# A GRU evaluated at a guessed path: a new order of the evaluation and of the linear steps, one product moved to GpSimd, no decay in the second pass

**Profiler page.** The page is one execution under the profiler, slowest core; times in us unless marked ns, Lnnn a source line. Parts: engine busy times, 40 slices in busy tenths (PEclk is TensorE's granted clock), DMA queues, the critical chain, the costliest instruction groups (busy, mean ns, idle before and its releaser), DMA issues. The chain is left out here.

```text
span 338.9 us, 8085 instructions; the slowest of 8 cores (332.9 to 338.9 us)
## 1 busy us (share of the span) xinstructions
PE 257.6 (76%) x3143; PEld 179.2 (53%) x3143; DVE 240.1 (71%) x687; ACT 168.5 (50%) x471; POOL 117.0 (35%) x190
## 2 busy tenths in 40 slices
PE   2589578677978769943887788749797797897886
PEld 2434456555666646832766566525354444443575
DVE  3558687887788684779666676617869889685574
ACT  3636355566475453563111122215487587688631
POOL 3487985000000000000500255400346679787500
PEclk9979785998599796985799899989898989799999
DMA  5993000000000000000000000000000000000001
GB/s 121 299 284 93 1 4 2 2 2 3 0 5 3 2 0 2 2 0 1 2 2 2 3 3 2 2 8 0 0 2 0 2 0 1 2 1 0 2 2 31
DMA packets 7647, 7.54 MB, mean 22 GB/s; under 512 B 2358, under 2 KB 6134, under 8 KB 7606
## 3 DMA queue, kind: packets, MB, share of 16 engines
q1 hardware_dynamic: 6768, 6.20, 6.5%
q10 hardware_dynamic: 838, 0.79, 0.8%
HBM read 6.73 MB, written 0.26 MB: 21 GB/s over the span
## 5 line engine op out<-in xcount | busy, mean ns | idle before, releaser
L1291 POOL TENSOR_TENSOR probs_lo<-probs,probs_hi 128x512 f16<-128x512 f32 (+3 forms) x48 | 44.0, 924 | 42.3 <-ACT probs_hi L1352 41.0
L1420 DVE TENSOR_REDUCE peak<-att_bank 128x1 f32<-128x512 f32 (+3 forms) x48 | 25.4, 548 | 10.4 <-PE att_bank L1591 8.9
L557 ACT ACTIVATE off<-gru_bank 128x128 f16<-128x128 f32 x32 | 8.9, 277 | 46.1 <-PE gru_bank L1041 43.1
L1351 ACT ACTIVATE probs<-att_bank 128x512 f32<-128x512 f32 (+3 forms) x48 | 23.7, 494 | 12.9 <-PE att_bank L1618 8.4
L939 PE MATMUL gru_bank<-zeros,w_hi 128*128 128x64 f16 x378 | 25.8, 204 | 0.0
L932 PE MATMUL gru_bank<-rh_hi,w_hi 128*128 128x64 f16 x156 | 12.5, 208 | 16.2 <-DVE rh_hi L767 12.2
L1352 ACT ACTIVATE probs_hi<-att_bank 128x512 f16<-128x512 f32 (+3 forms) x48 | 23.6, 492 | 0.0
L932 PE MATMUL gru_bank<-t_hi,w_hi 128*128 128x64 f16 x312 | 17.8, 206 | 5.0 <-DVE t_hi L782 2.6
L1588 PE MATMUL att_bank<-k_a,q_a 67*128 67x512 f16 (+3 forms) x48 | 16.5, 355 | 6.1 <-DVE peak L1420 5.7
L573 ACT ACTIVATE gru_bank<-gru_bank 128x128 f32<-128x128 f32 x39 | 10.2, 262 | 20.9 <-PE gru_bank L932 20.9
L939 PEld LDWEIGHTS gru_bank<-zeros,w_hi 128*128 128x128 f16 x378 | 20.1, 106 | 0.5
(11 more groups left out here) (314 smaller groups left out, 874.0 us busy)
## 6 DMA issues: line engine op xcount, KB each, us to landing
xT<-in_xT SPq DMA_DIRECT2D x2, 512.0 KB, 7.1
wo_raw<-in_woT SPq DMA_DIRECT2D x2, 512.0 KB, 9.2
w_raw<-in_W ACTq DMA_DIRECT2D x1, 512.0 KB, 9.9
w_raw<-in_W SPq DMA_DIRECT2D x1, 512.0 KB, 11.5
wq_raw<-in_wqT SPq DMA_DIRECT2D x1, 512.0 KB, 10.3
w_raw<-in_w1T SPq DMA_DIRECT2D x1, 512.0 KB, 9.1
w_raw<-in_w2T SPq DMA_DIRECT2D x1, 512.0 KB, 11.0
w_raw<-in_U ACTq DMA_DIRECT2D x1, 256.0 KB, 12.5
```

What stands on the lines that cost most here:

```text
L1291: G.tensor_tensor(tile_view(probs_lo[r], t), tile_view(probs[r], t), tile_view(probs_hi[r], t), ALU.subtract).then_inc(probs_split, 1)
L1351: A(tile_view(probs[r], t), tile, ACT.Exp, scale=SCORE_SCALE)
L1420: V.tensor_reduce(peak[:, c, g, qb:qb + 1], m_bank[turns.index(("max", i)) % 2][:, 0:max_width(i)], AX.X, ALU.max).then_inc(peak_done, 1)
```

**Timings so far.**

| what | value |
| --- | --- |
| time, median of 3 runs | 339.78 us (338.41 to 341.26) |
| the profiled execution: time / span of its slowest core | 341.76 us / 338.9 us |
| spans of the 8 cores | 332.9 to 338.9 us |
| 128 to 161 us, about the evaluation: TensorE, VectorE, ScalarE busy | 23.42, 24.07, 15.85 us of 33.00 |
| granted TensorE clock there | 0.76 |
| 161 to 190 us, about the first linear pass: TensorE, VectorE, GpSimd busy | 23.17, 19.68, 4.34 us of 29.00 |
| 190 to 219 us, about the second linear pass: the same | 23.38, 19.87, 14.83 us of 29.00 |
| granted TensorE clock in the two | 0.94 |

**Task.**

```python
def _L0_cond_ref(x, h0, W, W_b, U, U_b):          # x: (2, 1024, 256), h0: (2, 256)
    def step(h, xt):
        gi = sigmoid(concat([xt, h]) @ W + W_b)    # r, u
        r, u = gi[:, :units], gi[:, units:]
        c = tanh(concat([xt, r * h]) @ U + U_b)
        h_new = u * h + (1.0 - u) * c
        return h_new, h_new
    _, hs = lax.scan(step, h0, swapaxes(x, 0, 1))
    return swapaxes(hs, 0, 1)
...
x = x + attention(_L0_cond_ref(x, cond_1024, ...), ...)
x = x + mixture_of_experts(conditioning(x, cond_1024, ...), ...)
```

**Modification.** Five things change. In `evaluate`, TensorE takes the sums in the order r, c of the round before, u, inputs of c, where it took r, u, inputs of c, c. ScalarE follows: r, tanh of the round before, the fp16 copy of `rh_at`, the square, then the two sigmoids of u. On VectorE the four differences of neighbouring path steps are taken once, in the first round, into `rest`; `more_c` is gone, and `rest` is `u_less` plus that difference, with `u_less` now (u - 1)(h - c). In a linear step TensorE takes the products of `off` for u ahead of those of `off_rh` for c, and the product `off_u` = `off` x `u_at` is made by GpSimd. The second plain pass no longer updates `decay`; the scans behind it use that of the first.

```diff
@@ GpSimd
+        def carry(number, l):
+            pool.wait_ge(off_set, STEPS * number + l + 1)
+            G.tensor_tensor(off_u[:, :, :], off[:, :, :], u_at[:, :, l, :], ALU.mult).then_inc(off_u_set, 1)
...
         def history_from_path():
-            pool.wait_ge(path_set, 1 + STEPS)
-            pool.wait_ge(off_r_set, 1)
             step(G.memset(miss_sq[:, :, :, :], 0.0))
             for q in range(STEPS):
+                carry(0, q)
+                if q == 0:
+                    pool.wait_ge(path_set, 1 + STEPS)
                 last = G.tensor_copy(kept.hist_hi[:, :, :, q, :], in_blocks(path[:, :, q + 1, :]))
...
-            for q in range(STEPS - 1):
-                pool.wait_ge(off_kept, q + 1)
-                step(G.tensor_tensor(in_blocks(off_sq[:, :, :]), kept.hist_lo[:, :, :, q, :], kept.hist_lo[:, :, :, q, :], ALU.mult))
-                step(G.tensor_tensor(miss_sq[:, 1, :, :], miss_sq[:, 1, :, :], off_sq[:, :, :], ALU.add))
+            for q in range(STEPS):
+                carry(1, q)
+                if q:
+                    pool.wait_ge(off_kept, q)
+                    step(G.tensor_tensor(in_blocks(off_sq[:, :, :]), kept.hist_lo[:, :, :, q - 1, :], kept.hist_lo[:, :, :, q - 1, :], ALU.mult))
+                    step(G.tensor_tensor(miss_sq[:, 1, :, :], miss_sq[:, 1, :, :], off_sq[:, :, :], ALU.add))
@@ ScalarE, evaluate
                     A(quad(r_at, n), four_sums(r_bank, n), ACT.Sigmoid, scale=1 / WSCALE).then_inc(r4_set, 1)
+                if 1 <= n <= QUADS:
+                    act.wait_ge(c4_sum, n)
+                    A(quad(c_at, n - 1), four_sums(c_bank, n - 1), ACT.Tanh, scale=1 / WSCALE).then_inc(c4_set, 1)
+                if n < QUADS:
+                    act.wait_ge(rh4_set, n + 1)
+                    A(quad(rh_hi_at, n), rh_at[n % 2][:, :, :, :], ACT.Copy).then_inc(rh4_hi_set, 1)
...
+                if n < QUADS:
                     act.wait_ge(u4_sum, n + 1)
                     A(quad(u_not_at, n), ...); A(quad(u_at, n), ...).then_inc(u4_set, 1)
@@ VectorE, evaluate
+                if n == 0:
+                    for m in range(QUADS):
+                        V.tensor_tensor(quad(rest, m), quad(path, m), path[:, :, QUAD * m + 1:QUAD * (m + 1) + 1, :], ALU.subtract).then_inc(back_set, 1)
...
-                    V.tensor_tensor(more_c[:, :, :, :], quad(c_at, m), after, ALU.subtract).then_inc(more_set, 1)
...
-                    V.tensor_tensor(u_less[:, :, :, :], quad(u_at, m), less_c[:, :, :, :], ALU.mult).then_inc(u_less_set, 1)
+                    V.scalar_tensor_tensor(out=u_less[:, :, :, :], in0=quad(u_at, m), scalar=1.0, in1=less_c[:, :, :, :], op0=ALU.subtract, op1=ALU.mult).then_inc(u_less_set, 1)
...
-                    V.tensor_tensor(rest[m % 2][:, :, :, :], u_less[:, :, :, :], more_c[:, :, :, :], ALU.add).then_inc(rest_set, 1)
-                    V.scalar_tensor_tensor(out=quad(by_u, m), in0=quad(u_at, m), scalar=1.0, in1=u_less[:, :, :, :], op0=ALU.subtract, op1=ALU.mult).then_inc(by_set, 1)
+                    V.tensor_tensor(quad(rest, m), u_less[:, :, :, :], quad(rest, m), ALU.add).then_inc(rest_set, 1)
+                    V.tensor_tensor(quad(by_u, m), quad(u_at, m), u_less[:, :, :, :], ALU.mult).then_inc(by_set, 1)
@@ VectorE, linear_pass
                 V.tensor_tensor(off_r[:, :, :], off[:, :, :], r_at[:, :, l, :], ALU.mult).then_inc(off_r_set, 1)
-                V.tensor_tensor(off_u[:, :, :], off[:, :, :], u_at[:, :, l, :], ALU.mult).then_inc(off_u_set, 1)
@@ VectorE, the plain passes
-            steps(starts[i], False, path_too=(i == 1))
+            steps(starts[i], False, with_decay=(i == 0), path_too=(i == 1))
@@ TensorE, evaluate
                     four_inputs(r_bank, n, R)
-                    four_products(r_bank, n, R, quad(path, n), (w_hi, w_lo)).then_inc(r4_sum, 1)
-                    four_inputs(u_bank, n, U)
-                    four_products(u_bank, n, U, quad(path, n), (w_hi, w_lo)).then_inc(u4_sum, 1)
+                    four_products(r_bank, n, R, quad(path, n), both).then_inc(r4_sum, 1)
                 if n:
-                    if n >= 3:
-                        pe.wait_ge(c4_set, n - 2)
-                    four_inputs(c_bank, n - 1, C)
                     pe.wait_ge(rh4_hi_set, n)
...
+                if n < QUADS:
+                    if n >= 2:
+                        pe.wait_ge(u4_set, n - 1)
+                        pe.wait_ge(c4_set, n - 1)
+                    four_inputs(u_bank, n, U)
+                    four_products(u_bank, n, U, quad(path, n), both).then_inc(u4_sum, 1)
+                    four_inputs(c_bank, n, C)
@@ TensorE, linear_pass
+                pe.wait_ge(off_set, done + l + 1)
+                products(u_bank, l, U, off, (w_hi,), fresh).then_inc(off_u_sum, 1)
                 pe.wait_ge(off_rh_set, done + l + 1)
                 products(c_bank, l, C, off_rh, (w_hi,), fresh)
-                pe.wait_ge(off_set, done + l + 1)
-                products(u_bank, l, U, off, (w_hi,), fresh).then_inc(off_u_sum, 1)
```

More of the change, by code:

```diff
@@ L185, in gru_phase @@
     r_at, u_at, c_at = sb("r_at", steps_wide), sb("u_at", steps_wide), sb("c_at", steps_wide)
-    u_not_at, c_sq_at, rh_hi_at = sb("u_not_at", steps_wide, F16), sb("c_sq_at", steps_wide, F16), sb("rh_hi_at", steps_wide, F16)
+    u_not_at, rh_hi_at = sb("u_not_at", steps_wide, F16), sb("rh_hi_at", steps_wide, F16)
     by_r, by_u, by_c = sb("by_r", steps_wide, F16), sb("by_u", steps_wide, F16), sb("by_c", steps_wide, F16)
@@ L189, in gru_phase @@
     rh_at, rh_lo_at = [sb(f"rh_at{i}", four) for i in range(2)], [sb(f"rh_lo_at{i}", four, F16) for i in range(2)]
-    less_c, more_c, u_less, rest = sb("less_c", four), sb("more_c", four), sb("u_less", four), [sb(f"rest{i}", four) for i in range(2)]
+    less_c, u_less, rest = sb("less_c", four), sb("u_less", four), sb("rest", steps_wide)
     banks = [ctx.enter_context(nc.psum_tensor(f"gru_bank{i}", [P, 512], F32)) for i in range(8)]
@@ L220, in gru_phase @@
         "r4_sum", "u4_sum", "c4_sum", "r4_set", "u4_set", "c4_set", "c_sq_set"))
-    rh4_set, rh4_hi_set, rh4_lo_set, less_set, more_set, u_less_set, rest_set, rest_up_set, by_set = (sem(name) for name in (
-        "rh4_set", "rh4_hi_set", "rh4_lo_set", "less_set", "more_set", "u_less_set", "rest_set", "rest_up_set", "by_set"))
+    rh4_set, rh4_hi_set, rh4_lo_set, less_set, back_set, u_less_set, rest_set, rest_up_set, by_set = (sem(name) for name in (
+        "rh4_set", "rh4_hi_set", "rh4_lo_set", "less_set", "back_set", "u_less_set", "rest_set", "rest_up_set", "by_set"))
     off_start_set, off_sum, off_r_sum, off_u_sum, off_c_sum = (sem(name) for name in (
@@ L536, in evaluate @@
                     A(quad(r_at, n), four_sums(r_bank, n), ACT.Sigmoid, scale=1 / WSCALE).then_inc(r4_set, 1)
+                if 1 <= n <= QUADS:
[4 more added lines that the diff above has]
+                    A(quad(rh_hi_at, n), rh_at[n % 2][:, :, :, :], ACT.Copy).then_inc(rh4_hi_set, 1)
+                if 1 <= n <= QUADS:
+                    act.wait_ge(c4_set, n)
+                    A(quad(by_c, n - 1), quad(c_at, n - 1), ACT.Square).then_inc(c_sq_set, 1)
+                if n < QUADS:
                     act.wait_ge(u4_sum, n + 1)
@@ L539, in evaluate @@
                     A(quad(u_at, n), four_sums(u_bank, n), ACT.Sigmoid, scale=1 / WSCALE).then_inc(u4_set, 1)
[L540 to L546, removed]
                 if n >= 2:
@@ L549, in evaluate @@
                     first = QUAD * (n - 2) + 1
-                    A(rest_up[:, :, first:first + QUAD, :], rest[n % 2][:, :, :, :], ACT.Copy, scale=UP).then_inc(rest_up_set, 1)
+                    A(rest_up[:, :, first:first + QUAD, :], quad(rest, n - 2), ACT.Copy, scale=UP).then_inc(rest_up_set, 1)
         def linear_pass(number):
@@ L673, in evaluate @@
         def evaluate():
+            dve.wait_ge(path_set, 1 + STEPS)
+            dve.wait_ge(r4_set, 1)
             for n in range(QUADS + 1):
@@ L678, in evaluate @@
                     V.tensor_tensor(rh_at[n % 2][:, :, :, :], quad(r_at, n), quad(path, n), ALU.mult).then_inc(rh4_set, 1)
+                if n == 0:
+                    for m in range(QUADS):
+                        V.tensor_tensor(quad(rest, m), quad(path, m), path[:, :, QUAD * m + 1:QUAD * (m + 1) + 1, :], ALU.subtract).then_inc(back_set, 1)
                 if n:
-                    m, after = n - 1, path[:, :, QUAD * (n - 1) + 1:QUAD * n + 1, :]
+                    m = n - 1
                     dve.wait_ge(c4_set, n)
@@ L683, in evaluate @@
                         dve.wait_ge(by_set, 3 * m)
+                        dve.wait_ge(rest_set, m)
                     V.tensor_tensor(less_c[:, :, :, :], quad(path, m), quad(c_at, m), ALU.subtract).then_inc(less_set, 1)
-                    V.tensor_tensor(more_c[:, :, :, :], quad(c_at, m), after, ALU.subtract).then_inc(more_set, 1)
                 if n < QUADS:
@@ L690, in evaluate @@
                     dve.wait_ge(less_set, n)
```

(31 more changed lines are left out.)

**Outcome.** Change in run time: -2.6%.

The changed kernel takes 332.02 us (median of 4 runs, 329.61 to 333.05) beside 339.96 us before (338.41 to 341.26). The ratio is 0.9744, 95% interval 0.9697 to 0.9791: faster by 2.6%, or 8.7 us (0.0256 x 339.96); the two medians differ by 7.9 us, and the interval is 7.1 to 10.3 us. Ratios in this document are over fast runs alone (in a slow run the cores of one die show a lower granted clock and take longer), medians over all runs, so the two need not agree.

A forecast was written before the change was run, and what follows sets the result against it. VectorE was taken to set the evaluation's rounds, and nothing to run beside the evaluation and linear passes. From 339.8 us, 6 for the evaluation and 3.2 for the linear steps left 330.6 us, 326.5 to 335 in 8 cases of 10.

The forecast's parts named there:

- 3.2 had been forecast: Linear passes: a gain of 0.1 us for each of 32 steps, 3.2 us.
- VectorE sets the round: Evaluation: VectorE sets the 6.69 us round, nine operations every 0.61 us making 5.5, plus a 1.18 us wait for tanh.
- The wait came from the order of ScalarE's list: Evaluation: ScalarE makes the tanh behind rh_hi_at, itself behind VectorE's work; with tanh first the 1.18 us wait should go.
- the forecast operation of 0.6: Evaluation: more_c leaves the round for VectorE's idle time at the start, leaving eight operations, 4.9 us.
- the 6 us: Evaluation: 1.8 us saved in each of three rounds and 0.6 in the last, about 6 us in all.
- a forecast 0.10: Linear step: 0.1 us saved in each, off_c starting some 0.13 us earlier.
- the product `off_u` being gone from VectorE: Linear step: with this and off first, off_c starts some 0.13 us earlier; GpSimd's product comes just as TensorE wants it.
- dropping VectorE's update of `decay`: Second plain pass: counted as nothing, since the update fills a time in which VectorE waits for ScalarE.
- The forecast way to a slower kernel: Evaluation, linear passes: TensorE's lower clock costs two rounds 3.7 us each, late off_u eats linear gain; about 345 us; slower 0.04.

**Why the prediction was right.**

The prediction was 330.6 us; the kernel takes 332.02. By the ratio it is 8.7 us faster than before, by the medians 7.9, where 9.2 had been forecast. The main cause is the evaluation, where VectorE no longer waits 1.18 us for a tanh in two of the rounds and has one operation fewer in each: in the median of the eight cores it went from 31.6 to 25.8 us, 5.8 us less. With the new evaluation alone it took 26.3 us and the kernel was 4.6 us faster (interval 3.2 to 6.0). The linear passes gave 3.0 us (60.4 to 57.5), where 3.2 had been forecast.

That VectorE sets the round, with nine operations 0.61 us apart and a wait of 1.18 us for the tanh, was right. The wait came from the order of ScalarE's list, as forecast: ScalarE made an fp16 copy first, which needs VectorE's work of the round, and the tanh behind it, though its sums had been ready for 2.4 and 3.5 us in the two rounds that wait. With nothing changed but ScalarE's order the wait was gone, the round fell from 6.69 to 5.42 us, and the evaluation took 28.9 us (2.7 less). TensorE's order beside it gave another 1.2 us, by an earlier first tanh. VectorE's shorter list alone left the wait at 1.18 us, and the evaluation took 29.2 us (2.4 less, the forecast operation of 0.6 in each of four rounds). The orders together saved 3.86 us and VectorE's list 2.37, in sum 6.2 for the 5.8 of the whole: the parts nearly add up. Most of the difference is a new short wait in the changed kernel: in two rounds, on the slowest core, the operation that follows `less_c` (VectorE's operation that needs the tanh) begins 0.77 and 0.78 us after it and not 0.61, only when the fp16 copy is done.

Where the 6 us were put was off, and that the sum came out so near is in part luck. The prediction took 1.8 us off each of three rounds and 0.6 off the last. On the median core the three rounds, from one `less_c` to the next, took 4.82, 5.00 and 4.40 us after 6.69, 6.69 and 4.82 before, in sum 4.0 us less, for the third had no wait to lose; behind the last `less_c` it was 3.18 us for 3.66. That makes 4.5 us. The other 1.4 us came ahead of the first `less_c`, for which the prediction had no term: 8.36 us for 9.74 from TensorE's first matmul (8.18 for 10.64 on the slowest core). TensorE's order explains 1.2 us of that; the rest can be the clock, which on the slowest core was granted at 0.92 over the evaluation after and 0.76 before. The rounds themselves are the same within 0.02 us on all eight cores of a run, at granted clocks of 0.76 to 0.79 before and 0.88 to 0.95 after, and the evaluation's lengths do not overlap (at most 26.84 us after, at least 31.36 before).

In the linear step the size was nearly right: a step at the full clock lost 0.11 us (1.72 to 1.61) against a forecast 0.10, and VectorE's closing operation `off_c` came 0.12 us earlier against 0.13. The reason was half wrong: besides TensorE taking the products of `off` first, the prediction counted on the product `off_u` being gone from VectorE. With `off_u` put back on VectorE and TensorE's order kept, the step stayed at 1.60 us; with `off_u` on GpSimd and TensorE's old order it was 1.72 us, as before. What makes the gain is that the products of `off`, ready first, no longer stand behind those of `off_rh`, so that VectorE's `off_z`, which needs them, no longer delays `off_c`. GpSimd's product bought nothing. At the start of the second pass it even cost something: there GpSimd first makes the squares of the start values. This timeline of the changed kernel shows it:

```profile
182.67 0.45 POOL L446 TENSOR_TENSOR miss_sq<-off_sq 128x128 f32<-128x128 f32 x1
...
183.20 0.43 POOL L430 TENSOR_TENSOR off_u<-off,u_at 128x128 f16<-128x128 f16 x1
...
183.68 0.29 PE L1057 MATMUL gru_bank<-off_u,ident 128*128 128x128 f16 x1 [0.42 <-POOL off_u L430]
```

TensorE waits 0.42 us for it, once. Over the second pass the fastest core took 28.79 us with `off_u` on VectorE and 29.10 with it on GpSimd, both at a granted clock of 1.00. The Trainium skill (Perfetto Trace Analysis, Optimizing Scalar/DVE Operations) warns that moving work between VectorE and GpSimd might not help; the trace agrees, with a step of 1.60 us on VectorE and 1.61 on GpSimd.

That dropping VectorE's update of `decay` from the second plain pass is worth nothing, as forecast, can be read from the two traces and was not run by itself: VectorE's `rh_hi`, one in each step, follows `rh_hi` every 2.02 or 2.03 us in the second pass before (119.79, 121.81, 123.84, 125.87) and every 2.03 after (119.47, 121.50, 123.53, 125.56). The operation had filled a wait for ScalarE: without it VectorE stands idle for 0.18 us ahead of `rh_hi`.

The forecast way to a slower kernel, TensorE at its lower clock in two rounds and a late `off_u`, did not come: the evaluation ran at a granted clock of 0.92 on the slowest core, and `off_u` was in time but for that one step.

**What to carry to other kernels.**

Where an engine with an in-order list feeds the engine that sets the pace, look at what stands ahead of the operation that is waited for: an operation whose input is ready should not stand behind one that waits on the pacing engine itself. Moving such an operation up the list added no work here, and ScalarE's order gave 2.7 us, TensorE's order in the linear step 3.0. Before taking an operation off an engine, ask what ends that engine's idle time. `off_u` sat in a gap of VectorE that ends with TensorE's products, so taking it away left VectorE waiting all the same (0.30 us in TensorE's old order) and gave nothing. The evaluation's `more_c` gave 0.6 us in each round although VectorE still waited 1.18 us there, because that wait hung on VectorE's own product `rh_at`, which then came earlier.

**What the runs showed of the hardware.**

VectorE and GpSimd, working side by side, slowed each other. At the start of the first linear pass of the changed kernel (timeline):

```profile
155.58 0.43 POOL L430 TENSOR_TENSOR off_u<-off,u_at 128x128 f16<-128x128 f16 x1 [1.23 <-ACT off L567]
155.65 0.51 DVE L726 TENSOR_TENSOR off_r<-off,r_at 128x128 f16<-128x128 f16 x1
```

`off_r` takes 0.51 us where it begins 0.07 us behind GpSimd's `off_u`, and 0.28 us in most steps, where it begins first; there `off_u` takes 0.47 to 0.57 us over the eight cores and not 0.43, which it takes where it has VectorE's product 0.63 us ahead of it. The Trainium skill (SBUF — State Buffer, SBUF: two separate sides) says that VectorE and GpSimd share a pair of ports, and that of a VectorE operation with two inputs there and a GpSimd operation that reads there the one that comes second blocks fully. The trace agrees that the second is the one that pays, by up to 0.23 us. Whether it blocks fully the records do not tell: `off_r` ended at 156.16, 0.15 us after `off_u` and so less than its own 0.28 us later.

Stages with unchanged code differ from core to core and from run to run by more than some of the parts tested: attention and the experts took 116.6 us at a granted clock of 0.94 and 119.4 at 0.90, the second linear pass of before 30.53 us at 1.00 and 32.04 at 0.89. So the kernel gained less with the whole new evaluation alone (4.6 us) than with only the two orders in it (5.5 us), though its evaluation is 1.4 us shorter. In the two profiled executions the slowest cores took 336.3 and 335.2 us: the evaluation was 1.9 us shorter in the first, but the unchanged work ahead of it 1.1 us longer and the unchanged linear passes 1.9 us (61.5 and 59.7).
